# Wide cross-attention: context products one head group later, half-width pairs at the end of the low pass, whole-row score products

**Trace summary.** One profiled execution on the slowest core, in us unless ns is written; L12 is line 12 of the kernel. 1 busy time (PEld: TensorE's weight loads), 2 busy tenths in 40 slices (PEclk: granted clock), 3 DMA queues, 4 the chain that ended last, 5 costly groups with the idle time before them and its releaser, 6 DMA issues.

```text
span 1339.2 us, 22687 instructions
## 1 busy us (share of the span) xinstructions
PE 1257.0 (94%) x9152; PEld 848.8 (63%) x9152; DVE 919.4 (69%) x1693; ACT 617.0 (46%) x916; POOL 66.9 (5%) x88
## 2 busy tenths in 40 slices
PE   6888899899999999989898999999999999999897
PEld 4556596455555665768684466566655768998375
DVE  6756612788888988635535989888888357882556
ACT  6612311566566656413213666666665124652233
POOL 0000001000000000010001000000000001240100
PEclk9988999999999999999999999999999999999999
DMA  7210164366666667750210676767677724655000
GB/s 240 111 64 1 64 252 157 95 202 224 203 201 226 205 215 224 225 209 1 99 64 32 190 219 207 221 203 223 208 208 236 244 108 172 271 208 198 0 2 16
DMA packets 106072, 215.87 MB, mean 161 GB/s; under 512 B 10864, under 2 KB 76528, under 8 KB 98544
## 3 DMA queue, kind: packets, MB, share of 16 engines
q1 hardware_dynamic: 104816, 206.03, 47.2%
q0 software_dynamic: 1152, 8.39, 1.7%
HBM read 146.74 MB, written 67.63 MB: 160 GB/s over the span
## 4 chain that ended last, share of the span: by engine, by line
PE 64%; DVE 21%; DMA 7%; ACT 3%; issue 2%; POOL 2%; SPq 1%; DVEq 0%; POOLq 0%; ACTq 0%
PE ps L238 20%; PE ps L1903 4%; PE ps L1916 3%; PE ps L1904 3%; PE ps L1883 3%; PE ps L1905 3%; PE ps L1917 3%; PE ps L1884 3%; PE ps L1885 3%; PE ps L1886 3%; DMA ring<-blocks 2%; PE ps L1889 2%; PE ps L1847 2%; DMA blocks<-wk 2%; DMA xn_both<-blocks 2%
## 5 line engine op out<-in xcount | busy, mean ns | idle before, releaser
L634 ACT ACTIVATE wk<-ps,wk 128x1024 f32<-128x1024 f32 x128 | 142.8, 1116 | 191.8 <-DVE wk L1113 191.8
L1113 DVE TENSOR_REDUCE wk<-ps 128x1 f32<-128x1024 f32 x128 | 155.7, 1216 | 88.1 <-PE ps L1889 88.1
L643 ACT ACTIVATE wk<-wk 128x1024 f16<-128x1024 f32 x128 | 184.9, 1445 | 56.0 <-DVE wk L1120 51.5
L1126 DVE SCALAR_TENSOR_TENSOR wk<-wk 128x1024 f16<-128x1024 f32 x128 | 179.6, 1403 | 1.2 <-ACT wk L643 1.2
L1131 DVE STREAM_TRANSPOSE wk<-wk 128x1024 f32<-128x1024 f32 x128 | 156.9, 1226 | 0.1
L238 PE MATMUL ps<-wk,ring 128*128 128x128 f32 (+4 forms) x920 | 122.4, 290 | 5.1 <-DVE wk L1330 1.8
L238 PEld LDWEIGHTS ps<-wk,ring 128*128 128x128 f32 (+1 forms) x920 | 109.6, 193 | 14.1 <-issue 5.0
L238 PE MATMUL ps<-ring,wk 128*128 128x256 f32 (+2 forms) x456 | 99.7, 373 | 4.0 <-DVE wk L1273 1.4
L1883 PE MATMUL ps<-ctx_T,ring 128*128 128x512 f16 x256 | 97.2, 380 | 3.6 <-DVE ring L1109 3.0
L1886 PE MATMUL ps<-ctx_T,ring 128*128 128x512 f16 x256 | 96.9, 379 | 0.0
L1885 PE MATMUL ps<-ctx_T,ring 128*128 128x512 f16 x256 | 96.9, 379 | 0.0
(11 more groups left out here) (343 smaller groups left out, 2144.6 us busy)
## 6 DMA issues: line engine op xcount, KB each, us to landing
blocks<-wk SPq DMA_DIRECT2D x512, 128.0 KB, 3.4
ring<-blocks SPq DMA_DIRECT2D x40, 1024.0 KB, 5.6
ring<-units SPq DMA_DIRECT2D x34, 1024.0 KB, 6.3
xn_both<-blocks SPq DMA_DIRECT2D x22, 1024.0 KB, 5.5
ring<-experts SPq DMA_DIRECT2D x16, 1024.0 KB, 6.3
ring<-context SPq DMA_DIRECT2D x16, 384.0 KB, 3.9
wk<-context SPq DMA_DIRECT2D x16, 384.0 KB, 5.2
wk<-blocks SPq DMA_DIRECT2D x2, 1024.0 KB, 5.0
```

Of the source, the lines that this page charges most:

```text
L634: ACTE.activation(blocks, bank(2 * (t % 2), 2, 4, 128), ACT.Exp, bias=WNM[:, t % 4:t % 4 + 1], accum_out=WRS[:, t % 4:t % 4 + 1]).then_inc ...
L643: ACTE.activation(weight_halves(t)[0], WXP[:, t % 2, :], ACT.Identity, scale=WRI[:, t % 4:t % 4 + 1]).then_inc(xa_PH, 1)
L1113: DVE.tensor_reduce(WNM[:, t % 4:t % 4 + 1], bank(2 * (t % 2), 1024), X, ALU.max, negate=True).then_inc(xa_max, 1)
L1126: DVE.scalar_tensor_tensor(low, WXP[:, t % 2, :], WRI[:, t % 4:t % 4 + 1], high, ALU.mult, ALU.subtract).then_inc(xa_PL, 1)
```

**Timings so far.**

| | before |
|---|---|
| median of 3 runs | 1347.96 us (1343.58 to 1350.49) |
| profiled execution, device time | 1341.01 us |
| its span, first to last instruction | 1339.2 us |
| PE, DVE, ACT busy, share of the span | 94%, 69%, 46% |
| granted TensorE clock, mean | 0.989 |
| stretch of wide layer k = 0 | 236.9 to 585.0 us |
| stretch of wide layer k = 1 | 724.5 to 1068.7 us |

**Task.**

```python
q = hidden_states @ Wq
k = encoder_hidden_states @ Wk
v = encoder_hidden_states @ Wv
q = q.reshape(B, S, H, Dh).transpose(0, 2, 1, 3)
...
scores = jnp.einsum('bhsd,bhkd->bhsk', q, k) * scale
probs = jax.nn.softmax(scores, axis=-1)
out = jnp.einsum('bhsk,bhkd->bhsd', probs, v)
out = out.transpose(0, 2, 1, 3).reshape(B, S, H * Dh)
out = out @ Wo + bo
```

**Change tried.** Three edits in both wide layers.

1. **One group later.** PE's `attend_high` and `attend_low` and ACT's `attended` run two steps later; `heads`, `keys` from the third set on and DVE's `heads` move with them (keys by four steps, heads by two). Group 29 moves behind the loop. Wo is loaded after tile 61 instead of 59. Group 30 is fetched into the free halves of the two slots that hold the keys, group 31 into `xn_both`, and those two slots are released after `attend_low(30)` instead of after the last scores.
2. **Low pass.** The 64-feature remainder is multiplied with its high half alone: the 8 products with 128 output rows become 8 with 64 output rows each, in pairs for the upper and lower half of the output, behind the 8 whole ones.
3. **Scores.** The pair with 64 rows each becomes two products with all 128 rows.

```diff
             if g == 0:
                 return wv(8192, 2, 1024)
-            place = g % 3 if g < 30 else g - 29
+            if g == 30:
+                n = UIDX[u + "s1"] % NSLOT
+                return ring[:, n:n + 2, 0:1024]
+            place = g % 3 if g < 30 else 1
...
-            return 3 + 2 * j if hh == 1 else 8 * (hh - 1) + 2 * j
+            return 3 + 2 * j if hh == 1 else 8 * hh - 4 + 2 * j
...
-                if g >= 4:
-                    sp.wait_ge(xa_Z, 2 * (32 * k + g - (3 if g < 30 else 2)) + 2)
+                if g == 30:
+                    sp.wait_ge(xa_S, 64 * k + 56)
+                elif g >= 4:
+                    sp.wait_ge(xa_Z, 2 * (32 * k + g - 3) + 2)
...
-                    if t == 59:
+                    if t == 61:
                         sp.wait_ge(xa_Z, 2 * (32 * k + 27) + 2)
                         load(n)
...
-                    if s >= 7 and s % 2 == 1:
-                        attended((s - 7) // 2)
+                    if s >= 9 and s % 2 == 1:
+                        attended((s - 9) // 2)
...
-                        ins = PE.matmul(o, l1[half(n)], key_blocks(1, b, n, half(n)), start=False, stop=True)
+                        ins = PE.matmul(o, l1, key_blocks(1, b, n), start=False, stop=True)
...
-                        ins = PE.matmul(z2, CN[:, kt, 128:256], l_, start=False, stop=n == KT - 1,
-                                        skip_group_check=True)
+                    for n in range(GROUP):
+                        for e in range(2):
+                            kt = b * KT + GROUP * e + n
+                            _, l_ = turned_weights(k, g, GROUP * e + n)
+                            ins = PE.matmul(bank(4 + g % 2, 256, rows=half(e), at=256), CN[:, kt, 128 + D2 * e:128 + D2 * e + D2],
+                                      l_, start=False, stop=n == GROUP - 1, skip_group_check=True)
                     ins.then_inc(xa_Z, 1)
...
-                    if s >= 5 and s % 2 == 1:
-                        attend_high((s - 5) // 2)
-                    if s >= 6 and s % 2 == 0:
-                        attend_low((s - 6) // 2)
+                    if s >= 7 and s % 2 == 1:
+                        attend_high((s - 7) // 2)
+                    if s >= 8 and s % 2 == 0:
+                        attend_low((s - 8) // 2)
...
-                    if s >= 14 and s % 8 == 6:
-                        if s == 14:
+                    if s >= 16 and s % 8 == 0:
+                        if s == 16:
                             loaded(f"{L}_v")
-                        heads(s // 8 - 1)
-                pe.wait_ge(xa_S, 64 * k + 64)
-                release(2)
+                        heads(s // 8 - 2)
+                attend_high(29)
+                attend_low(29)
                 loaded(f"{L}_o")
...
                 attend_high(30)
                 attend_low(30)
+                pe.wait_ge(xa_Z, 64 * k + 62)
+                release(2)
```

More of the change, by code:

```diff
@@ L357, in turned_buffer @@
                 return wv(8192, 2, 1024)
-            place = g % 3 if g < 30 else g - 29
+            u = "L1x_" if k == 0 else "L2x_"
+            if g == 30:
+                n = UIDX[u + "s1"] % NSLOT
+                return ring[:, n:n + 2, 0:1024]
+            place = g % 3 if g < 30 else 1
             if place == 1:
                 return xn_both[:, :].rearrange("p (j m) -> p j m", j=2)
-            u = "L1x_" if k == 0 else "L2x_"
             return unit(u + ("q" if place == 2 else "o"), 0, 2, 1024)
@@ L657, in wide @@
                 keys_high(0, 1)
-                for s in range(70):
+                for s in range(72):
                     if s < 64:
@@ L1156, in wide @@
                                 keys_low(hh, j)
-                    if s >= 15 and s % 8 == 7:
-                        heads(s // 8 - 1)
+                    if s >= 17 and s % 8 == 1:
+                        heads(s // 8 - 2)
+                heads(6)
             def wide_out(k):
@@ L1910, in attend_low @@
                     b = g % 8
-                    z1, z2 = bank(4 + g % 2, 256), bank(4 + g % 2, 256, at=256)
+                    z1 = bank(4 + g % 2, 256)
                     for n in range(KT):
```

**After the run.** Change in run time: -1.3%.

The changed kernel takes 1330.85 us (median of 4 runs, 1327.00 to 1333.70), the kernel before, run beside it, 1349.02 (4 runs). The ratio is 0.9871 [0.9827, 0.9914]. The ratios are worked out from all runs and are not the quotients of the medians. Both intervals hold a gain of 12 to 17 us; the forecast was 1330, by a sum of -17.7, which lies inside the first interval and at the edge of the second.

The account below looks back on a forecast made before the run. PE, with hardly a gap, was taken to bound the wide layers; -21.0 + 0 - 12.5 + 7.8 + 3.0 + 2.6 + 2.4 = -17.7 us, from 1348 to 1330, eight in ten 1318 to 1344.

Parts of the forecast that it names:

- low pass: PE's low pass: half-width pairs run side by side at 0.109 us, shortening the pass from 1.89 to 1.45-1.57 us; -21.0 us.
- scores: PE's score tiles: ten whole products take 2.157 us against 2.14 before; put at nothing, within 2 us either way.
- fetch waits of the high pass: PE's waits in `attend_high` for DMAs fetching turned weights: all go with two steps more slack; -12.5 us.
- wait at `keys(1, 1)`: Start of each layer, behind step 5's scores: PE waits 3.9 us for banks that DVE empties; +7.8 us.
- DVE keeping up: While the first keys are copied, DVE has little to spare against PE: 1.5 us a layer, +3, bounds 0 and +8.
- `heads(6)`: Layer's end, step 64: PE waits for ACT's `attended(27)`, 1.3 us a layer; +2.6, bounds +1.5 and +4.
- Wo: Layer's end: the Wo load lands after PE asks for it, 1.2 us a layer; +2.4, bounds 0 and +5.
- the waits that only move: Rival, chance 0.14: start, DVE and end waits at their bounds, 4 us of late fetches left; -5 us, 1343.
- the rival of the dear pairs: Low-pass pairs take turns at 0.216 us: +9.7 us, 1358, a loss from 0.178 a pair; chance 0.08.
- ACT moves alike and the order stays: Where keys or `heads` move, DVE, ACT and PE move alike, so their order stays; no term was put for it.
- the rival that the edits do not add up: Rival set for the experiments: each edit takes part of its worth from the other; no size or chance given.

Follow-up runs that it names:

- scores_only: The kernel before with only the score pairs of 64 rows made whole-row products: 1346.41 us, ratio 1.0007 [0.9985, 1.0028] to the kernel before.
- change_again: The changed kernel measured once more, in a second series: 1328.71 us, ratio 0.9896 [0.9869, 0.9924] to the kernel before.
- after_clock: The changed kernel plus 16 products without use in the wait before `keys(1, 1)`: 1330.62 us, ratio 0.9903 [0.9879, 0.9928] to the kernel before.
- later_only: The kernel before with only the products one group later, without the new low pass and whole-row scores: 1349.12 us, ratio 1.0037 [1.0015, 1.0059].
- after_turns: The changed kernel with the low pass's four upper-half products issued first, then the four lower: 1332.47 us, ratio 0.9898 [0.9865, 0.9932] to the kernel before.
- after_stores: The changed kernel with each turned-group fetch issued behind the next tile's stores: 1323.05 us, ratio 0.9847 [0.9825, 0.9869] to the kernel before.
- later_low: The changed kernel without whole-row scores, the pairs of 64 rows being back: 1335.31 us, ratio 0.9908 [0.9879, 0.9937] to the kernel before.
- low_only: The kernel before with only the new low pass: 1338.91 us, ratio 0.9953 [0.9934, 0.9972] to the kernel before.

**Why the prediction came out, step by step.**

The number was right, and its large terms too. Several small ones were missing, so the sum is less right than the forecast. Measured in the profile of the changed kernel, both layers:

| step of the sum | put, us | measured, us |
|---|---|---|
| low pass | -21.0 | -22.1 |
| scores | 0 | 0 (scores_only) |
| fetch waits of the high pass | -12.5 | -12.5 |
| wait at `keys(1, 1)` | +7.8 | +7.3 |
| clock behind that wait | none | +3.4 |
| DVE keeping up | +3.0 | +0.3 |
| `heads(0)` | none | +3.5 |
| `heads(6)` | +2.6 | +4.6 |
| clock behind `heads`, second layer | none | +3.4 |
| Wo | +2.4 | +1.7 |
| sum | -17.7 | -10.4 |

The windows say -10.0, which is short of the range put (-12 to -22) and closer to it than to the -5 of the waits that only move; change_again's -13.1 lies inside it. The lines come from the rows above: the low pass is 12 x (1.80 - 1.53) + 12 x (1.89 - 1.54) + 8 x (1.89 - 1.44) = 11.0 a layer; `heads` is the distance from the low pass's start less 1.44, so 1.35 and 2.19 for `heads(0)`, 1.56 and 3.01 for `heads(6)`; DVE's line is 7.6 - 2 x 3.67.

*The low pass.* The forecast is right within 0.04 us in all three of its lengths, and the rival of the dear pairs is out: 0.115 a pair, not 0.178 or more. The rule of the Trainium skill, "TensorE: Matmul & The Clock Gate", section "Part 3: Packing small matmuls", that a weight load hides only where the row groups differ, does not hold for these pairs: by the estimate of 107 ns it would have added as much again to each.

*Fetch waits and the wait at the start.* They are right in place and size: 3.67 for 3.9. But the step priced only the wait, and put the clock behind it at nothing. The clock that falls there costs 1.7 us more each time (1.64 by after_clock); it fell at the start of both layers in every profile with this wait (the changed kernel, later_only, after_turns, change_again, after_stores, later_low) and in none without it.

*One group later, DVE.* The 3 us were not needed; DVE kept up.

*The end of the layer.* `heads(6)` waited as argued: in after_stores, where stores are hardly delayed, its wait is 0.9 a layer (1.1 by the measure of the table), against 1.3 put. The other 0.7 of that run's 1.6 a layer stands in front of `heads(7)`, in the kernel before as well. What lies above 1.1 in the changed kernel, 0.5 and 1.9 us, is laid to the queue. Wo was put at 1.2 a layer; it is 1.72 and none here, 1.84 and 1.55 in change_again.

*The step that failed* is the assumption that, where keys and `heads` move, ACT moves alike and the order stays, so nothing new arises at `heads(0)`. ACT was counted by its instructions and not by its wait for stores behind a fetch; after_stores, in which the wait at `heads(0)` is gone in both layers, shows this to be the cause. A late store does not always reach PE: in later_low ACT waits 20.5 us for stores and PE never at `heads(0)`. The rival that the waits only move had this in it ("stores and fetches share one queue"), but looked for the harm in the fetch and not in the store.

*Single edits.* Their effects by the ratios are about -6, +5 and +1 us, together 0; the whole change gives -14 to -17. By the layers of single profiles it is -10.7, +4.8 and -0.6, together -6.5, against -10.0 and -13.1, so the size of the gap is less sure than its sign. The waits suggest why: the shorter pass needs the slack that the later products give, and these cost more than they give until PE is fast enough to run into the fetches. So the rival that the edits do not add up holds; the prediction costed the change as a whole and so did not suffer by it.

*Why 1330 nevertheless.* The layers of the two profiles account for 10.0 and 13.1 us, the medians for 18.2 and 14.4. A true effect of some 12 to 14 us lies in both intervals and near both profiles; if it is that, the first series came out low by chance, and that the forecast met it within 1 us is luck, since the sum behind it is 7 us larger than what the profile shows. Whether some us outside the layers belong to the change is not shown: the rest of the program varied by 9 us among these profiles, and without the estimate for the clock it is 633.4 us before and 636.2 and 634.9 with the change, which is no sign of a gain there.

**What to carry to other kernels.**

Price a moved or shortened stage together with what feeds it: an edit that shortens the bound engine's stream is worth only what its inputs' slack allows, and an edit that only buys slack may look like a loss when tried alone. A new wait on the matmul engine, of 3.7 to 4.0 us here, can have a second price, the clock behind it; splitting the wait avoided that here, and gave 0.6 us a layer, since the parts were longer in sum. When a large fetch and small stores share a queue, look at who waits for the store's buffer: it may be worth putting the fetch last.

**What the runs showed that was not expected.**

- Half-width f16 products on the two halves of the array's columns run side by side in whichever order they are issued: alternating or four and four, the pass is 1.53 to 1.54 us.
- Behind PE's wait at the start of a layer, 3.67 us (3.99 in later_only and later_low), the granted clock was 0.50 for about 3.4 us (6.8 at one place each of those two). With 16 idle-filling products in that wait it stayed at 1.00. Shorter waits went both ways: behind 2.0 and 2.9 us at `heads` the clock fell in one profile of the changed kernel, and behind 1.8 and 2.3 us at the same places it did not in the other; in low_only it fell behind a wait of 1.9 us for a fetch and not behind one of 2.2.
- Stores of 128 KB behind a fetch of 1 MB landed after 5.1 us, the page's median being 3.7. ACT's waits for stores went from 4.5 us in the profile before to 21.7, with no DMA added, and to 2.9 by a change of order. Most of the growth came with the later products: low_only has 5.8 us, later_only 14.8.
